# Zeroing two score rings by DMA from a small zeroed buffer instead of by GpSimd memsets

### What does this kernel compute?

```python
xn = _layernorm(x)
q1, k1, q2, k2, v = jnp.split(xn @ Wqkv, [C, 2 * C, 3 * C, 4 * C], axis=-1)   # C = 128; 16 heads of 8, 8, 8, 8, 16
A1 = _causal_sdpa(q1, k1, v)
A2 = _causal_sdpa(q2, k2, v)
diff = A1 - lam * A2
diff = (1.0 - LAMBDA_INIT) * diff / jnp.sqrt(jnp.mean(diff * diff, axis=-1, keepdims=True) + EPS)
attn = diff.transpose(0, 2, 1, 3).reshape(Bx, Tx, Cfull) @ Wproj
gate_weights = _softmax(xn @ Wg + bg)          # the two largest of eight are kept as comb
h = gelu(xn @ W1[e] + b1[e])                   # for each expert e
eo = gelu(h @ W2[e] + b2[e]) @ W3[e] + b3[e]
out = x + attn + sum over e of comb[e] * eo[e]
```

### What was edited?

GpSimd zeroes `outT` (128 x 1024 words, unused until the attention loop) as its first instruction. SyncE's queue, after the loads of x and of the projection weights, writes that buffer four times over the 2 MB of `q_ring` and twice over the 1 MB of `k_ring`. The two GpSimd memsets of the rings are gone. GpSimd now waits for both zeroing DMAs before it issues the DMAs of the -1 rows, and SyncE waits for them before it loads the first units.

```diff
@@ sync engine, after the loads of x and of the weights
+            zeros = outT[:, :, :].rearrange("p r n -> p (r n)")
+            words = T * 2
+            sp.wait_ge(zeros_set, 1)
+            for ring, n in ((big[:, q_at:q_at + q_words], q_words // words), (shared[:, 0:half], half // words)):
+                sp.dma_start(ring.rearrange("p (k n) -> p k n", n=words),
+                             zeros.unsqueeze(1).to_broadcast([P, n, words])).then_inc(rings_zeroed, 16)
@@ sync engine, before the loads of the first three units
-                    sp.wait_ge(rings_set, 2)
+                    sp.wait_ge(rings_zeroed, 16 * 2)
@@ gpsimd
             own = Steps(pool, consts)
+            pool.memset(outT[:, :, :], 0.0).then_inc(zeros_set, 1)
             own.done(pool.memset(ident[:, :], 0.0))
...
-            pool.memset(q_ring[:, :, :, :], 0.0).then_inc(rings_set, 1)
-            pool.memset(k_ring[:, :, :, :], 0.0).then_inc(rings_set, 1)
             pool.memset(vbuf[:, v_words:], 0.0).then_inc(rings_set, 1)
             pool.memset(v_all[:, :, :, :, VD:VW], 1.0).then_inc(rings_set, 1)
             pool.wait_ge(consts, CONSTS)
-            pool.wait_ge(rings_set, 2)
+            pool.wait_ge(rings_zeroed, 16 * 2)
             for r in range(4):
                 pool.dma_start(k_ring[MAX_AT:P, r, :, :], minus1[0:3, :].rearrange("p (j n) -> p j n", j=2)
                                ).then_inc(minus_in, 16)
...
-            pool.wait_ge(rings_set, 4)
+            pool.wait_ge(rings_set, 2)
@@ scalar engine, before the copies of v
-                    act.wait_ge(rings_set, 4)
+                    act.wait_ge(rings_set, 2)
```

More of the change, by code:

```diff
@@ L273, in build @@
         rings_set = sem("rings_set")
+        zeros_set = sem("zeros_set")
+        rings_zeroed = sem("rings_zeroed")
         minus_in = sem("minus_in")
```

### What does the profiler show before the change?

The page is one execution under the profiler, slowest core; times in us unless marked ns, Lnnn a source line. Parts: engine busy times, 40 slices in busy tenths (PEclk is TensorE's granted clock), DMA queues, the critical chain, the costliest instruction groups (busy, mean ns, idle before and its releaser), DMA issues.

```text
span 742.2 us, 18185 instructions
## 1 busy us (share of the span) xinstructions
PE 679.7 (92%) x5378; PEld 490.8 (66%) x5411; DVE 408.6 (55%) x874; ACT 348.3 (47%) x830; POOL 347.0 (47%) x554
## 2 busy tenths in 40 slices
PE   0999579999999999999986899999999999999991
PEld 0555345555555555555533799999999999999990
DVE  5676888888888888888847522332223322233210
ACT  0332257766666666666673142333333433334330
POOL 9343045555555555555566324344443444444421
PEclk9999889999999999999998999999999999999997
DMA  5469622313132313232117611212212122121124
GB/s 174 159 220 314 197 80 61 100 58 100 58 100 58 100 58 96 63 88 70 56 41 255 231 28 30 35 28 42 35 29 35 28 42 35 28 35 28 35 24 127
DMA packets 55997, 62.79 MB, mean 85 GB/s; under 512 B 7191, under 2 KB 48247, under 8 KB 55942
## 3 DMA queue, kind: packets, MB, share of 16 engines
q1 hardware_dynamic: 40662, 41.33, 17.5%
q0 software_dynamic: 8704, 10.37, 8.7%
q10 hardware_dynamic: 6608, 10.81, 4.7%
HBM read 39.84 MB, written 24.33 MB: 86 GB/s over the span
## 4 chain that ended last, share of the span: by engine, by line
PE 84%; DVE 7%; DMA 3%; issue 2%; ACT 2%; SPq 1%; POOL 0%; DVEq 0%; ACTq 0%; POOLq 0%
PE bank L1332 28%; PE bank L1224 11%; PE bank L1167 11%; PE bank L1355 10%; PE bank L1211 9%; PE bank L1169 4%; PE bank L1181 3%; PE bank L1234 2%; PE bank L1311 2%; PE bank L1243 1%; DVE mx L911 1%; PE bank L1325 1%; PE bank L1353 1%; DMA sums<-d_all,idx 1%; DVE big L882 1%
## 5 line engine op out<-in xcount | busy, mean ns | idle before, releaser
L911 DVE TENSOR_REDUCE mx<-bank 128x1 f32<-128x384 f32 (+3 forms) x352 | 207.7, 636 | 42.8 <-PE bank L1169 41.3
L805 ACT ACTIVATE shared<-bank 128x512 f32<-128x512 f32 (+1 forms) x352 | 180.2, 553 | 86.0 <-PE bank L1211 48.5
L840 ACT ACTIVATE d_all<-bank,b12T 128x128 f32<-128x128 f32 x312 | 89.1, 369 | 151.0 <-PE bank L1332 151.0
L1332 PE MATMUL bank<-d_all,x_all 128*128 128x128 f32 x1248 | 145.7, 275 | 0.1
L1332 PEld LDWEIGHTS bank<-d_all,x_all 128*128 128x128 f32 x1248 | 142.4, 192 | 0.4 <-ACT d_all L840 0.4
L1167 PE MATMUL bank<-shared,big 125*128 125x384 bf16 (+3 forms) x512 | 129.1, 303 | 9.9 <-DVE mx L911 8.1
L626 POOL TENSOR_SCALAR_AFFINE_SELECT shared<-shared 128x512 f32<-128x512 f32 x128 | 80.8, 639 | 93.7 <-ACT shared L805 92.7
L1111 DVE COPY d_all<-bank 128x256 f32<-128x256 f32 x39 | 16.6, 425 | 174.5 <-PE bank L1325 174.5
L1211 PE MATMUL bank<-big,shared 128*128 128x256 bf16 (+3 forms) x480 | 110.3, 297 | 1.4 <-ACT shared L805 0.9
L1169 PE MATMUL bank<-causal,identb 128*128 128x128 bf16 x512 | 98.7, 221 | 0.0
L1167 PEld LDWEIGHTS bank<-shared,big 125*128 125x128 bf16 x512 | 49.4, 98 | 70.3 <-DVE mx L911 60.5
(11 more groups left out here) (161 smaller groups left out, 683.7 us busy)
## 6 DMA issues: line engine op xcount, KB each, us to landing
big<-in_L_ffn_W ACTq DMA_DIRECT2D x16, 512.0 KB, 3.7
big<-q_stack SPq DMA_DIRECT2D x64, 96.0 KB, 2.2
shared<-k_stack SPq DMA_DIRECT2D x64, 96.0 KB, 2.2
shared<-in_L_ffn_W SPq DMA_DIRECT2D x8, 512.0 KB, 8.1
q_stack<-big SPq DMA_DIRECT2D x8, 384.0 KB, 3.1
k_stack<-big SPq DMA_DIRECT2D x8, 384.0 KB, 3.3
x_all<-in_L_attn_x SPq DMA_DIRECT2D x4, 512.0 KB, 9.1
q_stack<-big SPq DMA_DIRECT2D x8, 256.0 KB, 3.2
```

The lines of the kernel that those rows point to most:

```text
L805: act.activation(pt[kb][:, h0:h0 + heads, :], src, ACT.Exp, scale=SCALE).then_inc(exp_done, 2 if last and n == M_AT - 1 else 1)
L840: ins = act.activation(hT[layer][:, q, c, :], bank[2 * layer + q][:, c * P:(c + 1) * P], ACT.Gelu, bias=b12T[:, bass.ds((layer * NE + e) * ...
L911: dve.tensor_reduce(mx[:, r % 2, h0:h0 + heads, t], src, X, ALU.max).then_inc(s_read, 2 if first and n == O_AT - 1 else 1)
L1332: mm = pe.matmul(o[:, c * P:(c + 1) * P], w[:, k * H + c * P:k * H + (c + 1) * P], rows[:, k, :], start=(k == 0), stop=(k == chunks - 1))
```

### How long did it take before?

| What | Value |
|---|---|
| Time, median of 3 runs | 743.63 us (743.14 to 744.12) |
| Span of the profiled execution | 742.2 us |
| PE busy | 679.7 us (92%) |
| DVE busy | 408.6 us (55%) |
| ACT busy | 348.3 us (47%) |
| POOL busy | 347.0 us (47%) |
| First layer norm instruction of DVE | at 7.55 us |
| Share of PE busy from 16 to 20 us, from 20 to 24 us | 1.14 of 4 us, 2.83 of 4 us |
| PE busy from 24 to 60 us | all of it |

### Did it help?

The kernel needs nearly the same time, 0.18% less.

The kernel after takes 741.88 us (median of 20 runs, 739.78 to 743.47), the kernel before in the same comparison 743.18 us (20 runs, 741.42 to 744.70). The ratio is 0.9982, with a 95% interval of 0.9975 to 0.9989: about 1.3 us faster. The profiled execution spans 740.6 us instead of 742.2 us.

What follows compares the result with a forecast made beforehand. The opening stage was taken as bound by batch 0's layer norm, then TensorE, the splitting and the stack writes. 6.57 us gained less 1.9 given back left 4.7, forecasting 738.9 us, range 736.3 to 741.7.

Steps and rivals of the forecast that it cites:

- a long VectorE instruction (6.74 us on a tile of 128x4) goes with GpSimd's memsets: Opening stage, line 882: VectorE held out while GpSimd writes memsets; without that, 0.17 us instead of 6.74.
- The zeroing costs about 9 us of DMA time and ends near 24 us, mostly in an idle gap: DMA queues, nearly idle from 15 to 26 us: 3.15 MB at up to 344 GB/s takes about 9.2 us.
- GpSimd makes its first third part at about 27.5 us: GpSimd, opening stage: after the zeroing wait, -1 rows (2.60 us) and one more DMA, 27.5 instead of 21.2 us.
- The four subtractions catch up while TensorE runs ahead; 1.9 us are given back: GpSimd's four subtractions of 1.16 us, opening stage: they catch up, so only 1.9 us of the gain is lost.
- the shifted pace: GpSimd's first third part if everything moved up fully: 27.76 - 6.57 = 21.2 us.
- Everything behind the instruction moves up by 6.57 us: Path behind VectorE's line 882: all of it starts earlier by 6.74 - 0.17 = 6.57 us.
- The idle stretches among the stack writes absorb part: Stack writes, opening stage: idle stretches absorb part of GpSimd's delay; no separate size, within the 1.9 us given back.
- The way to the other side, a zeroing so slow that GpSimd comes late: Copies inside SBUF take 28 us, not 9; third parts start near 46 us; time about 755 us; slower: chance 0.05.

### Why was the prediction wrong?

The direction was right, and so was the reading that a long VectorE instruction (6.74 us on a tile of 128x4) goes with GpSimd's memsets: without the ring memsets it takes 0.17 us, a removal of 6.57 us at the head of the path. The size was wrong: 4.7 us were forecast, about 1.3 were measured (741.88 against 743.18 us, ratio 0.9982, 0.9975 to 0.9989).

**The main cause of the measured outcome** is that the change puts GpSimd behind the zeroing DMAs. They land at 23.1 us, GpSimd then issues the -1 rows, and its first third part of a projection starts at 26.71 us, only 1.05 us earlier than before. With nothing but that wait and the -1 rows moved behind the four third parts of batch 0, all DMAs kept, that part started at 24.12 us and the gain was 3.6 us (ratio 0.9951, 0.9932 to 0.9970). With TensorE's start also freed of the load of Wproj, moving the wait alone took the ratio from 1.0010 to 0.9921, which is 6.6 us.

Point by point:

- *The zeroing costs about 9 us of DMA time and ends near 24 us, mostly in an idle gap.* Right for the end and for the gap: it landed at 23.1 us, at rates up to 417 GB/s. Traffic is not what took most of the gain: the kernels with the wait moved have all of it and gained 3.6 and 5.9 us.
- *GpSimd makes its first third part at about 27.5 us.* Right within a microsecond: 26.71.
- *The four subtractions catch up while TensorE runs ahead; 1.9 us are given back.* This is the step that failed. Not 1.9 but about 5.3 of the 6.57 us were given back, some 4.1 of them here. The forecast put GpSimd's first third part 6.3 us behind the shifted pace (27.5 against 21.2 us) and let the catching up hide all but 1.9 us, a term that no row sized. TensorE could not run ahead: between VectorE and GpSimd there are two buffers, so VectorE's third subtraction stood 2.74 us until GpSimd was through with its first; the gate logits stand behind it in VectorE's program order; TensorE needs a bank of its result memory that they free and stopped for 2.12 us; and after the stop it was granted 0.63 and 0.52 of its full clock from 32 to 36 us, so that the projections of batch 1 took 8.06 instead of 7.03 us. TensorE was 5.6 us ahead of the kernel before when it began the gate logits of batch 0 (27.25 against 32.86 us), and 1.5 us ahead behind the projections of batch 1 (41.75 against 43.29 us).
- *Everything behind the instruction moves up by 6.57 us.* Not quite: TensorE began 5.36 us earlier, as it now waits for the load of Wproj, which lands near 13.4 us and which ended no wait while TensorE began at 18.86. This was a second limit, hidden behind the first: with TensorE freed of Wproj but GpSimd's wait kept, TensorE began 5.9 us earlier and the kernel gained nothing (ratio 1.0010, 0.9999 to 1.0021); with the wait moved as well, the kernel gained 5.9 us (ratio 0.9921, 0.9905 to 0.9938), nearly the whole 6.57.
- *The idle stretches among the stack writes absorb part.* Not shown, and one write went the other way: the last stack write of batch 1 landed after 4.67 us instead of 3.02, and with it the first load of a unit was issued at 50.89 us, 0.1 us later than before. About 0.9 us then came back, because one issue of these loads had taken 1.59 us in the profile of the kernel before and none took more than 0.59 us now. Nothing in the forecast accounts for that, and part of the small gain that was measured may be luck of this kind.
- *The way to the other side, a zeroing so slow that GpSimd comes late.* The mechanism was real, and at a much smaller delay than the one priced: with half the bytes zeroed, over fewer partitions, the zeroing landed at 25.6 instead of 23.1 us, the first third part started at 29.23 us, and the kernel was slower than before (ratio 1.0036, 1.0017 to 1.0056).

Why VectorE was held out for 6.74 us: on the trace, the instruction started while the first ring memset ran and ended at 16.14 us, with the last of GpSimd's memsets (16.12 us); with the two ring memsets gone it takes 0.17 us. The Trainium skill, in "SBUF — State Buffer", section "SBUF: two separate sides", says that GpSimd and VectorE, for some of VectorE's instructions only, have one pair of SBUF ports in common, which the one that starts first holds for a whole instruction while the other stands still. This trace agrees that the wait is total, with 6.74 us; but here VectorE did not get in between one memset and the next either, for the wait spanned the ends of three. It agrees, too, that not every VectorE instruction is held out: in the kernel before, the four statistics instructions of the layer norm ran beside the first memset and took 1.40 us, as against 1.41 us in the kernel after, where no memset ran.

```profile
7.55 1.40 DVE L874 BATCH_NORM_STATS2 big<-x_all 128x6 f32<-128x256 f32 x4 [7.40 <-DMA x_all<-in_L_attn_x]
```

That it was the ports was not tested by itself.

### What carries over to other kernels?

A job moved from an engine to DMA keeps its consumers: look at where the wait for it now stands in each engine's program order, and put it behind the work that does not need it. Here that place alone was worth 2.3 us (3.6 against 1.3, worked from the two ratios as 0.31% of 743 us), more than the change itself. When a wait at the head of a path goes, ask which wait ends second and third; here they were the zeroing and a weight load, and the removal of both brought 5.9 of the 6.57 us.

### What did the runs show of the hardware that was not expected?

Fewer bytes to fewer partitions took longer: zeroing 1.57 MB in DMAs over 48, 48, 32 and 32 partitions landed at 25.6 us, zeroing 3.15 MB in two DMAs over all 128 at 23.1 us, with 137 to 266 GB/s from 16 to 20.8 us against about 410 from 16 to 20 us. The Trainium skill, in "SBUF — State Buffer", section "Door 1: The DMA port swizzle (why `[64,N]` ≈ `[32,N]`)", says that a transfer's rate depends on how many of the memory's DMA ports its partitions reach. The run agrees in direction; its edit also made two of the four DMAs write rows of 2 instead of 4 KB, so it does not tell the two apart.

In the kernel after, the last write of batch 1 to the stack took 4.67 us to land instead of 3.02 in before, and in the four other kernels with zeroing DMAs about 4.7 us. The DMA view of the kernel after, 44 to 54 us in slices of 0.25 us:

```profile
GB/s 344 315 377 344 332 348 348 336 352 336 315 344 348 320 422 319 320 287 41 8 16 25 25 20 25 0 0 0 0 0 0 53 254 172 217 184 234 172 234 197
```

From 48.5 to 50.25 us only 8 to 41 GB/s are moved, about a sixteenth of the rate before it, as if one of the sixteen DMA engines were behind the others by that much. It is about 1.6 us of the loads' start in each of these kernels. All five with zeroing DMAs have it and the one without has not; that one engine lags, and how the zeroing would cause it some 20 us after it ended, is not shown and stays open.
